# Two-layer cross attention on one core: the last unit's weights and output sum made by VectorE instead of GpSimd, and its transposes put ahead of a projection

**Profiler page.** One profiled execution on the slowest core, in us unless ns is written; L12 is line 12 of the kernel. 1 busy time (PEld: TensorE's weight loads), 2 busy tenths in 40 slices (PEclk: granted clock), 3 DMA queues, 4 the chain that ended last, 5 costly groups with the idle time before them and its releaser, 6 DMA issues.

```text
span 245.6 us, 8270 instructions
## 1 busy us (share of the span) xinstructions
PE 205.3 (84%) x3220; PEld 163.8 (67%) x3220; DVE 199.1 (81%) x339; ACT 179.8 (73%) x386; POOL 177.4 (72%) x258
## 2 busy tenths in 40 slices
PE   3713889899869997999799979997999799999663
PEld 1211657677656886698668866886788677888552
DVE  7689765648884999699969998799869987878982
ACT  3442589989976889878987998789768969586401
POOL 6998339258658655997599839994896389687672
PEclk9975599999976999999999999999999999999999
DMA  6499753553563265224643364416120110201003
GB/s 194 114 264 231 192 127 90 165 167 99 141 166 111 70 188 175 64 59 138 175 127 90 108 175 136 112 49 173 47 64 10 37 35 27 86 3 48 0 0 88
DMA packets 32741, 26.68 MB, mean 109 GB/s; under 512 B 3146, under 2 KB 30522, under 8 KB 32702
## 3 DMA queue, kind: packets, MB, share of 16 engines
q1 hardware_dynamic: 31110, 24.82, 36.6%
q10 hardware_dynamic: 1592, 1.32, 2.6%
HBM read 11.09 MB, written 2.12 MB: 54 GB/s over the span
## 4 chain that ended last, share of the span: by engine, by line
PE 34%; DVE 18%; ACT 16%; issue 15%; POOL 12%; DMA 3%; ACTq 1%; DVEq 0%; SPq 0%; POOLq 0%
DVE negm L1409 5%; ACT probs L1165 5%; PE ps_tok L803 5%; PE ps_l L857 3%; PE ps_prep L738 3%; DVE s L1506 3%; PE ps_prep L756 2%; PE ps_b L683 2%; PE ps_prep L821 2%; DVE prod L1447 2%; ACT kv L1149 2%; PE ps_a L705 2%; ACT kvf L1150 2%; DMA kst<-k 2%; POOL o L566 2%
## 5 line engine op out<-in xcount | busy, mean ns | idle before, releaser
L1409 DVE TENSOR_REDUCE negm<-ps_a 128x8 f32<-128x1024 f32 x60 | 73.0, 1217 | 13.5 <-PE ps_a L705 13.4
L1165 ACT ACTIVATE probs<-ps_b 128x1024 f32<-128x1024 f32 x64 | 65.0, 1015 | 8.2 <-PE ps_b L683 7.2
L705 PE MATMUL ps_a<-kst,qst 62*128 62x128 bf16 x480 | 24.6, 223 | 11.4 <-DMA kst<-k 6.9
L683 PE MATMUL ps_b<-qst,kst 64*128 64x128 bf16 x512 | 25.6, 220 | 3.2 <-ACT probs L1165 2.3
L705 PEld LDWEIGHTS ps_a<-kst,qst 62*128 62x128 bf16 x480 | 16.3, 97 | 14.5 <-issue 9.6
L857 PE MATMUL ps_l<-kv,onehot 128*128 128x128 bf16 x288 | 21.4, 219 | 4.6 <-DVE vpad L1436 2.1
L857 PEld LDWEIGHTS ps_l<-kv,onehot 128*128 128x128 bf16 x288 | 17.3, 98 | 8.1 <-issue 3.3
L683 PEld LDWEIGHTS ps_b<-qst,kst 64*128 64x128 bf16 x512 | 14.9, 94 | 11.0 <-issue 2.7
L515 POOL TENSOR_TENSOR kvf<-kvf,kv 128x512 f32<-128x512 f32 x16 | 18.2, 1159 | 1.3 <-ACT kvf L1150 1.3
L566 POOL TENSOR_TENSOR o<-prod 128x256 f32<-128x256 f32 x14 | 10.7, 767 | 11.5 <-DVE prod L1447 11.5
L519 POOL TENSOR_TENSOR kv<-kvf,kv 128x512 bf16<-128x512 f32 x16 | 18.5, 1161 | 0.2 <-ACT kv L1156 0.2
(11 more groups left out here) (201 smaller groups left out, 575.7 us busy)
## 6 DMA issues: line engine op xcount, KB each, us to landing
qst<-q SPq DMA_DIRECT2D x48, 128.0 KB, 2.4
kst<-k SPq DMA_DIRECT2D x38, 128.0 KB
xT<-in_xT_dram SPq DMA_DIRECT2D x8, 256.0 KB, 3.4
cT<-in_ctxT_dram SPq DMA_DIRECT2D x8, 256.0 KB, 3.1
cg<-in_ctx_dram SPq DMA_DIRECT2D x8, 256.0 KB, 4.4
xres<-in_x_dram SPq DMA_DIRECT2D x8, 256.0 KB, 4.5
out_dram<-outg SPq DMA_DIRECT2D x7, 256.0 KB, 2.9
kst<-k ACTq DMA_DIRECT2D x10, 128.0 KB
```

The source lines that it names most:

```text
L683: last = nc.tensor.matmul(ps_b[:, 512 * e + (t % 4) * P:512 * e + (t % 4 + 1) * P], kst[p][rows, t, at:at + S], qst[p][rows, t, at:at + S] ...
L705: last = nc.tensor.matmul(bank[:, 512 * e + (t % 4) * P:512 * e + (t % 4 + 1) * P], qst[p][rows, t, at:at + S], kst[p][rows, t, at:at + S] ...
L1165: act.activation(probs[b % 3][:, 1024 * c:1024 * (c + 1)], ps_b[:, :], ACT.Exp, scale=SCALE).then_inc(exp_ok, 1)
L1409: nc.vector.tensor_reduce(negm[j % 2][:, b % 2, :, 4 * c:4 * c + 4], max_bank(i)[:, :].rearrange("p (e t k) -> p e t k", e=2, t=4), AX.X, ...
```

**Old kernel.**

| what | us |
|---|---|
| median of 3 runs | 247.32 |
| lowest and highest run | 245.33, 247.56 |
| the profiled execution, its own time | 247.48 |
| its span in the profile | 245.6 |
| TensorE matmul busy | 205.3 (84%) |
| VectorE busy | 199.1 (81%) |
| ScalarE busy | 179.8 (73%) |
| GpSimd busy | 177.4 (72%) |

**Computes.**

```python
def _L1_xattn_ref(x_tokens, ctx, ctx_index_per_token, gamma_q, gamma_kv, Wq, Wk, Wv, Wo):
    ...
    mask = (jnp.abs(ctx_pos - ctx_index_per_token[:, :, None]) <= 1)[:, None]
    scores = jnp.einsum('bhqd,bhkd->bhqk', q, k) / math.sqrt(hd)
    w = jnp.square(jax.nn.relu(scores))
    w = jnp.where(mask, w, 0.0)
    denom = jnp.maximum(w.sum(-1, keepdims=True), EPS_DEN)
    out = jnp.einsum('bhqk,bhkd->bhqd', w / denom, v)
    out = out.transpose(0, 2, 1, 3).reshape(B, T, D)
    return x_tokens + out @ Wo.T
```

**Change tried.** For unit L + 1, VectorE makes the weights and the sum over the three positions, with new functions `last_weights` and `last_sum`; GpSimd no longer does. TensorE transposes unit L + 1 before it projects unit L. In VectorE's list `last_sum` stands ahead of the results of group M and of the units L and L + 1.

```diff
@@ gpsimd, end of the list
             weights(L)
             sum_v(2 * M + 1)
             denominator(L + 1)
-            weights(L + 1)
             sum_v(2 * L)
-            sum_v(2 * L + 1)
@@ tensor, end of the list
             project_wo1(M)
             pe.wait_ge(q1_ok, L + 1)
             turn_o1(L)
+            turn_o1(L + 1)
             project_wo1(L)
-            turn_o1(L + 1)
             project_wo1(L + 1)
@@ vector, new functions
+            def last_weights(w):
+                some = unit(w)[1]
+                dve.wait_ge(rec_ok, w + 1)
+                dve.wait_ge(wn_ok, w)
+                nc.vector.tensor_tensor(wn[:, some, :, :], w48[:, some, :, :], rec[:, some, None, :].to_broadcast([P, size(w), 3, H]), ALU.mult).then_inc(wn_ok, 1)
+
+            def last_sum(j):
+                g, some = j // 2, slice(2 * (j % 2), 2 * (j % 2) + 2)
+                pv = products_v(g)
+                dve.wait_ge(prodv_ok, 2 * j + 2)
+                dve.wait_ge(o1_ok, j)
+                dve.wait_ge(o1T_ps, L)
+                nc.vector.tensor_tensor(o1[:, some, :], pv[:, some, 0, :], pv[:, some, 1, :], ALU.add).then_inc(o1a_ok, 1)
+                dve.wait_ge(o1a_ok, j + 1)
+                nc.vector.tensor_tensor(o1[:, some, :], o1[:, some, :], pv[:, some, 2, :], ALU.add).then_inc(o1_ok, 1)
@@ vector, end of the list
             reciprocal1(L + 1)
+            last_weights(L + 1)
             product_v(l + 2)
             product_v(l + 3)
+            last_sum(2 * L + 1)
             result(M)
             result(L)
             result(L + 1)
```

**After the run.** The edit hardly moved the run time (-0.4%).

| what | before | after |
|---|---|---|
| median of 10 runs, us | 246.62 | 245.67 |
| lowest and highest run, us | 245.33, 247.56 | 245.27, 246.60 |
| the profiled execution, its own time, us | 247.48 | 245.66 |
| its span, us | 245.6 | 243.9 |
| VectorE busy, us | 199.1 | 199.1 |

The ratio of after to before is 0.996, with a 95% interval of 0.9941 to 0.9978. That is 0.95 us between the medians, and 0.5 to 1.5 us by the interval (0.0022 and 0.0059 times 246.62).

A forecast was written before the change was run, and what follows sets the result against it. The prediction took the kernel's end to be bound by one chain passing between engines, not a busy engine. A last sum 1.0 us sooner, less 0.1 to 0.2 us for stores, gave net -0.85 us: 246.5 us, range 245.1 to 247.5.

The forecast's parts named there:

- the gain in the chain: Tail, last unit's output sum: with VectorE adding, ready near 240.1 us instead of 241.09, 1.0 us sooner.
- the queue as the obstacle: GpSimd's tail: the sum for the unit before stands first, so the last sum ends at 241.09, products ready at 239.24.
- VectorE's weights gain little: Last unit's weights on VectorE: expected from 237.7 to about 238.15 us, products ending near 239.25, both as before.
- The projection of the first unit fits into ScalarE's copy: TensorE's tail: the first half's projection fits into ScalarE's copy, its sum long ready; last result starts near 241.8 us.
- The deduction for late and bunched stores: Kernel end: the group before's result waits about 0.9 us, the three stores come closer together; 0.1 to 0.2 us off.
- The way to the other side: Tail: VectorE's weights held through both GpSimd adds (2 x 0.73 us), sums near 240.9, results and stores bunched: 247.6 us.

**Why the prediction was right, and where it was off.**

**Outcome.** 246.5 us was forecast, with a range of 245.1 to 247.5 and a chance of 0.94 on a change within 1%. Measured were 245.67 us and a ratio of 0.996 (0.9941 to 0.9978). The level was 0.8 us too high mostly because the forecast started from a median of before of 247.32 us over 3 runs, which over 10 runs is 246.62; the difference was forecast as 0.85 us and is 0.95. The two forecasts test the mechanism little: with no gain at all, 246.62 us would have lain in the range too. That the net came within 0.1 us is in part luck, as the gain in the chain was put at 1.0 us and measured 0.97, and the 0.1 to 0.2 us taken off it did not appear. What bears the mechanism out are the traces.

**The main cause.** The last unit's output sum is ready 0.97 us sooner, counted from the end of its reciprocal (2.47 against 3.44 us), and what follows takes 1.72 us in both kernels. It is sooner because VectorE adds in 0.88 us what takes GpSimd 1.52 us, and because the last sum no longer waits behind GpSimd's sum of the first unit. In the two traces the adds themselves give 0.64 us, the wait between the last products and the first add 0.30 (0.33 before, 0.03 after), and the products, which end 0.03 us sooner, the rest. With the sum alone put back on GpSimd the last sum was ready 3.15 us after the reciprocal, so of the 0.97 us 0.68 hang on which engine adds. With the weights alone put back on GpSimd the last result started at 4.65 us instead of 4.19, so 0.46 hang on clearing GpSimd's list: with the sum on VectorE it still waits for GpSimd's sum of the first unit, which then ended at 1.95 us instead of 1.13. With TensorE's old order put back it started at 4.31, so 0.12 hang on that. These three overlap (they add up to more than 0.97). All of them are read from one trace per kernel; the timed runs are too coarse to tell these kernels apart.

**The step that was off: the queue as the obstacle.** The prediction read the 1.85 us between the last products (239.24) and the end of the last sum (241.09) as GpSimd's queue standing in the way. Of that at most 0.33 us was queue; 1.52 us was GpSimd's own adding. The run with only the sum put back on GpSimd shows it: its queue was empty, it waited 0.50 us for the products, and the sum came only 0.29 us sooner than before. The size of the prediction's gain stayed right, since it priced VectorE's adds at 0.42 us each, which is what both took.

**VectorE's weights gain little.** The prediction expected the weights on VectorE to end no sooner than on GpSimd, because a small VectorE operation that starts inside a GpSimd one ends just after it. This held: the products started 0.53 us after the reciprocal instead of 0.56. The reason also held. The weights took 0.40 us beside GpSimd's add and ended 0.11 us after it (237.34 against 236.50 + 0.73); with GpSimd held back until they were made they took 0.26 us (one execution). The Trainium skill's page "SBUF — State Buffer", section "Who interferes with whom", says that a VectorE instruction with two SBUF inputs contends with a GpSimd instruction that reads SBUF, that the shared ports are an exclusive lock, and that the order of issue decides who blocks. The traces agree in that the weights end just behind GpSimd's add, at a price of 0.14 us here. But they end only 0.11 us behind it and take 0.26 us undisturbed, so part of their time had passed before the add ended. Taking the contention away by holding GpSimd back cost more than it gave, as the first unit's sum then came late (last result at 4.59 us).

**The projection of the first unit fits into ScalarE's copy.** This held, with nothing to spare. TensorE ran it from 239.70 to 240.31, ScalarE copied the second unit's transposes from 239.90 to 240.28, and the last projection began at 240.34, 0.44 us after the copy began, as before. At the lower clock it doesn't fit: in the kernel before with only TensorE's order changed, where the granted clock was 0.50, the last projection began 0.61 us after the copy (242.65 and 242.04).

**The deduction for late and bunched stores.** Forecast were 0.1 to 0.2 us; measured 0.02, which is within the rounding of the spans to 0.1 us. The result of the group before did start 0.89 us later (2.39 us after the reciprocal instead of 1.50). But from the end of the last result to the end of the span it is 2.39 us (243.9 - 241.51) against 2.37 before (245.6 - 243.23). The issues view of the last 8 us, kernel before (size, then us from issue to landing):

```profile
out_dram<-outg SPq DMA_DIRECT2D x1, 256.0 KB, 4.0
out_dram<-outg SPq DMA_DIRECT2D x2, 128.0 KB, 2.1
```

and kernel after:

```profile
out_dram<-outg SPq DMA_DIRECT2D x1, 256.0 KB, 2.3
out_dram<-outg SPq DMA_DIRECT2D x2, 128.0 KB, 1.9
```

The three stores lie closer together and none takes longer.

**The way to the other side** was that VectorE's weights would be held through both of GpSimd's adds. They were held for one only: GpSimd's second add started at 237.30, when VectorE's weights were nearly through, and the products read PSUM and ran beside it at their usual 0.56 and 0.55 us.

**What is left open.** TensorE's clock may fall in the tail of some executions of either kernel. With TensorE's gaps filled in the kernel before, its time was 0.9989 of before (0.9962 to 1.0016). So no gain from the clock was seen, but that interval is too wide to exclude a few tenths of a us in the executions that left no profile. Their clocks in the mean over the span make it unlikely: 0.951 or less in 8 of 50 executions of the kernel before, and 0.955 to 0.958 in all ten of the kernel after. The 0.97 us of the two traces holds no such part: both have the clock at 1.00 through the last projection. Whether the last sum's move would have gained anything by itself, with the weights and TensorE's order as before, was not run. By the rows of before it would have gained next to nothing (an estimate): TensorE began the first unit's projection at 240.64 us and the last transposes right behind it at 241.19, 0.10 us after the last sum.

**What to carry to other kernels.**

In a tail that is one chain through several engines, split a wait in front of a step into the queue (the engine still at something else) and the step's own time on that engine: here 0.33 us was queue and 1.52 us the adds, and an empty queue left the second as it was; moving the adds to VectorE made it 0.88 us. When one half of a piece of work moves, look at what the moved half has to wait for on the old engine: the sum's move was worth 0.46 us less until the weights had gone as well. A few tenths of a us in a kernel whose runs spread over 2 us are read from the trace, counted from an event inside the tail, since profiled executions differed by 0.74 us before the first changed line.

**What the runs showed of the hardware.**

TensorE's clock can fall within a tail. In the kernel before with only TensorE's order changed, TensorE worked 0.41 us in the 2.2 us ahead of the second unit's transposes; the granted clock went from 1.00 to 0.50 (2.4 to 1.2 GHz), a projection of four 128x128 matrices took 1.06 us instead of 0.71, and the last result started 0.68 us later than in the kernel before. In the changed kernel with the last sum back on GpSimd it had worked 0.41 us in 1.9 us, the clock of its last projection was 0.71 in the mean and that projection took 0.91 us. The kernel before had worked 0.97 us in the 2.3 us from 238.90 to 241.20 and stayed at 1.00, and so did it with its gaps filled. These are single profiled executions, but in the first of these kernels the clock in the mean over the span was 0.947 to 0.949 in 8 of 12 executions, against 0.951 or less in 8 of 50 of the kernel before. Idleness alone did not bring the fall at once: in the kernel after, TensorE did nothing from 241.05, and the clock was still at 1.00 from 242.50 to 243.00 and at 0.98 from 243.00 to 243.50. The Trainium skill's page "TensorE: Matmul & The Clock Gate", section "What's actually happening", says that the clock is set by how busy TensorE has recently been; the rows of the tails with 0.41 and 0.97 us of work agree with it. They suggest that, on a path that waits for other engines, TensorE's work that can be done in a gap is better done there.

GpSimd's fp32 add of 128x256 took 0.72 to 0.73 us and VectorE's 0.42 us, a ratio of 1.7. The Trainium skill's "GPSIMD Engine Reference", section "Elementwise — side-by-side cycle accounting", has 1.96 times for a longer add; the trace's ratio is smaller at this size.
